# Norms, router and gates between attention and experts: weights centred once, logits from the un-normed sum, a running count, gate arithmetic on GpSimd

**Profiler page.** How to read it: one execution, slowest core, us unless ns; L and a number is a source line. 1 busy time by engine, 2 the same in 40 slices (tenths; PEclk the granted TensorE clock), 3 DMA queues, 4 the chain that set the end, 5 groups by cost and what they waited for, 6 DMA issues and landing times.

```text
span 1369.5 us, 18056 instructions
## 1 busy us (share of the span) xinstructions
PE 1310.8 (96%) x6012; PEld 1080.9 (79%) x6012; DVE 878.5 (64%) x1211; ACT 682.4 (50%) x939; POOL 387.7 (28%) x316
## 2 busy tenths in 40 slices
PE   6999999999999999999998998987999999999995
PEld 5888888888878888888886776776888888888884
DVE  5544444444585444444437847877999999999992
ACT  3333333333334333333326837733787777877772
POOL 2222222222244222222223728611122222222210
PEclk9999999999999999999999999976999999999998
DMA  7222222232213222222300000531446931566312
GB/s 265 103 102 92 92 92 92 98 111 97 92 62 117 98 92 92 92 92 104 107 35 1 1 1 0 187 137 32 139 127 202 307 103 31 185 201 202 84 22 77
DMA packets 51256, 142.57 MB, mean 104 GB/s; under 512 B 4576, under 2 KB 5088, under 8 KB 51168
## 3 DMA queue, kind: packets, MB, share of 16 engines
q1 hardware_dynamic: 45968, 129.53, 26.6%
q0 software_dynamic: 5232, 12.32, 4.7%
HBM read 225.72 MB, written 12.58 MB: 174 GB/s over the span
## 4 chain that ended last, share of the span: by engine, by line
PE 87%; DVE 7%; issue 2%; ACT 2%; DMA 1%; POOLq 0%; POOL 0%; SPq 0%; ACTq 0%; DVEq 0%
PE bank L1314 27%; PE bank L1315 27%; PE bank L1316 27%; PE bank L1322 4%; DVE activated L1071 1%; DVE probT_lo L1078 1%; ACT prob L731 1%; PE bank L1446 1%; DVE stats_b L833 1%; DVE q_o L1011 1%; PE bank L1548 1%; ACT probT_hi L725 0%; PE bank L1447 0%; DMA acc_rows<-x_res,to_row 0%; DVE xn L852 0%
## 5 line engine op out<-in xcount | busy, mean ns | idle before, releaser
L461 POOL TENSOR_TENSOR ctxN_lo<-ctxN_raw,ctxN_hi 128x512 fp32r<-128x512 f32 x128 | 165.7, 1295 | 502.6 <-DVE ctxN_hi L902 502.6
L908 DVE TENSOR_TENSOR hid<-bank,activated 128x512 f32<-128x512 f32 x128 | 88.4, 691 | 278.9 <-ACT activated L610 278.9
L610 ACT ACTIVATE activated<-bank 128x512 f32<-128x512 f32 x128 | 76.6, 598 | 355.1 <-PE bank L1316 355.1
L1314 PE MATMUL bank<-xT_hi,ctxT_lo 128*128 128x512 f32 x512 | 200.4, 391 | 4.3 <-DVE ctxT_lo L895 4.3
L1314 PE MATMUL bank<-ctxN_hi,hidT_lo 128*128 128x512 f32 x512 | 199.9, 390 | 1.0 <-POOL ctxN_lo L461 0.9
L1315 PE MATMUL bank<-xT_lo,ctxT_hi 128*128 128x512 f32 x512 | 199.6, 390 | 0.0
L1316 PE MATMUL bank<-xT_hi,ctxT_hi 128*128 128x512 f32 x512 | 199.6, 390 | 0.0
L1315 PE MATMUL bank<-ctxN_lo,hidT_hi 128*128 128x512 f32 x512 | 199.5, 390 | 0.0
L1316 PE MATMUL bank<-ctxN_hi,hidT_hi 128*128 128x512 f32 x512 | 199.5, 390 | 0.0
L994 DVE TENSOR_TENSOR gu_lo<-raw,gu_hi 128x2048 fp32r<-128x2048 f32 x69 | 156.1, 2289 | 9.6 <-ACT gu_hi L668 6.0
L1314 PE MATMUL bank<-gu_hi,xT_lo 128*128 128x512 f32 x376 | 150.4, 400 | 5.4 <-issue 2.3
(11 more groups left out here) (222 smaller groups left out, 2397.1 us busy)
## 6 DMA issues: line engine op xcount, KB each, us to landing
raw<-in_gate_up SPq DMA_DIRECT2D x69, 1024.0 KB
ctxT_raw<-in_ctx_turned SPq DMA_DIRECT2D x64, 512.0 KB, 3.9
ctxN_raw<-in_ctx_rows SPq DMA_DIRECT2D x64, 512.0 KB, 4.7
wo_raw<-in_gate_up SPq DMA_DIRECT2D x23, 1024.0 KB
xn<-in_down SPq DMA_DIRECT2D x23, 1024.0 KB
x_res<-in_down SPq DMA_DIRECT2D x23, 1024.0 KB
acc_rows<-x_res SPq DMA_DIRECT2D x9, 256.0 KB, 2.2
xn_rows<-xn SPq DMA_DIRECT2D x8, 256.0 KB, 2.0
```

The costliest lines, as they stand in the source:

```text
L461: nc.gpsimd.tensor_tensor(ctxN_lo[:, k % 2, :], ctxN_raw[:, (k // 2) % 2, k % 2, :], f32(ctxN_hi[:, k % 2, :]), ALU.subtract).then_inc(ctx ...
L610: nc.scalar.activation(activated[:, k % 2, :], X1[k % 2][:, :], ACT.Gelu_apprx_tanh).then_inc(gelu_done, 1)
L908: V.tensor_tensor(hid[:, k % 2, :], X1[k % 2][:, :], activated[:, k % 2, :], ALU.mult).then_inc(hid_done, 1)
L1314: nc.tensor.matmul(out_ap, l_lo, r_hi, start=start and i == 0, stop=False)
```

**Old kernel.**

| | before |
|---|---|
| time, median of 3 runs | 1369.21 us |
| profiled execution: its own time, its span | 1371.38 us, 1369.5 us |
| TensorE busy | 1310.8 us (96%) |
| VectorE busy | 878.5 us (64%) |
| ScalarE busy | 682.4 us (50%) |
| GpSimd busy | 387.7 us (28%) |
| mean granted TensorE clock | 0.978 |
| chain that ended last, by engine | PE 87%, DVE 7%, issue 2%, ACT 2%, DMA 1% |

**Reference program.**

```python
# three residual blocks on x (2 x 512 tokens, width 512)
x = x + xattn(layernorm(x), ctx)              # gelu(x ctx^T) * (x ctx^T), times ctx; 8192 context rows for each batch
x = x + attn(layernorm(x), ...)               # layer_norm again, 8 heads of 64, out @ Wo, layer_norm(out, w, b)
x = x + ffn(layernorm(x), ...)                # mixture of 8 experts, 2 of them for each token

# in ffn
logits = x @ router_w.T
m1 = max(scores); mask1 = (m1 - scores) / maximum(abs(scores), m1) > 2 * 0.01
gate1 = softmax(where(mask1, -inf, scores)) at argmax          # the same again without the first expert
h = silu(x @ w_gate[e].T) * (x @ w_up[e].T);  out += gate * (h @ w_down[e].T)
```

**Change tried.** The output weights `wo_raw` are centred over their columns during the cross attention, and the router's weights over the width, so that neither the mean of the output product nor that of the router's input has to be subtracted later. The variance of the output product becomes a mean of squares by ScalarE. The logits are taken from the transposed residual sum itself, without its mean and scale; the scale enters on GpSimd in `gates()`. The logits of the first four tiles move into the last units of the self attention. Ranks come from a running count by a scan on VectorE and two matmuls. The masks and the gates move from VectorE to GpSimd, and the matmuls that tabulate the weights go behind the second gate and up product of the first expert step. `weigh()` stays where it was on VectorE: behind `split_lo(3)`, ahead of the first step's other VectorE work.

```diff
+        LOGIT_AT = UNITS + 6
+
+
+        LAST_POWERS = (("y", 1), ("y", 2), ("c", 1), ("y", 3), ("c", 2), ("y", 4), ("c", 3), ("c", 4))
...
-            for g in range(1, TB + 1):
-                power("y", g)
-                power("c", g)
+            for n, g in LAST_POWERS:
+                power(n, g)
+
+            weight_steps = [0]
+
+            def then(ins):
+                weight_steps[0] += 1
+                ins.then_inc(weight_step, 1)
+                pool.wait_ge(weight_step, weight_steps[0])
+
+            def gates():
+
+                G = nc.gpsimd
+                whole = [P, 2, NT, E]
+                gap, keep, beyond = r_gap[:], r_keep[:], r_limit[:]
+                tops = r_top[:].unsqueeze(3).broadcast_to(whole)
+                scores = logit[:].unsqueeze(1).broadcast_to(whole)
+                share, others = r_tmp[0][:], r_tmp[3][:]
+                shares = share.unsqueeze(1).broadcast_to(whole)
+                pool.wait_ge(tops_ready, 2)
+                then(G.tensor_scalar_mul(share, logit[:], JITTER))
+                then(G.tensor_scalar_mul(r_limit_top[:], r_top[:], JITTER))
+                then(G.tensor_tensor(gap, tops, scores, ALU.subtract))
+                then(G.tensor_tensor(keep, gap, r_limit_top[:].unsqueeze(3).broadcast_to(whole), ALU.subtract))
+                then(G.tensor_scalar(keep, keep, 0.0, None, ALU.is_gt))
+                for op in (ALU.subtract, ALU.add):
+                    then(G.tensor_tensor(beyond, gap, shares, op))
+                    then(G.tensor_scalar(beyond, beyond, 0.0, None, ALU.is_gt))
+                    then(G.tensor_tensor(keep, keep, beyond, ALU.mult))
+                then(G.tensor_scalar(keep, keep, -1.0, 1.0, ALU.mult, ALU.add))
+                pool.wait_ge(hots_ready, 1)
+                then(G.tensor_scalar(others, r_hot[:, 0], -1.0, 1.0, ALU.mult, ALU.add))
+                then(G.tensor_tensor(keep[:, 1], keep[:, 1], others, ALU.mult))
+                then(G.tensor_scalar_max(gap, gap, 0.0))
+                pool.wait_ge(norm_rstd["c"], TB + 1)
+                G.tensor_tensor(gap, gap, rstd["c"][:].unsqueeze(1).unsqueeze(3).broadcast_to(whole), ALU.mult).then_inc(route_gap, 1)
+
+            def weights():
+
+                G = nc.gpsimd
+                keep = r_keep[:]
+                pool.wait_ge(route_exp, 1)
+                then(G.tensor_tensor(keep, keep, r_exp[:], ALU.mult))
+                half, quarter = r_half[:], r_half[:, :, :, 0:2]
+                then(G.tensor_tensor(half, keep[:, :, :, 0:4], keep[:, :, :, 4:8], ALU.add))
+                then(G.tensor_tensor(quarter, half[:, :, :, 0:2], half[:, :, :, 2:4], ALU.add))
+                then(G.tensor_tensor(r_sum[:].unsqueeze(3), quarter[:, :, :, 0:1], quarter[:, :, :, 1:2], ALU.add))
+                flat = r_mult[:].rearrange("p n t -> p (n t)")
+                then(G.tensor_tensor(flat, r_sum[:].rearrange("p n t -> p (n t)"), minus_one[:], ALU.pow))
+                then(G.tensor_copy(pick_hi[:], r_mult[:]))
+                then(G.tensor_tensor(pick_lo[:], r_mult[:], f32(pick_hi[:]), ALU.subtract))
+
+            def place_weights():
+
+                pool.wait_ge(block_in, 1)
+                for f, part in ((2, f32(pick_hi[:])), (3, pick_lo[:])):
+                    nc.gpsimd.tensor_tensor(block_hot[:, :, f, :], f32(block_hot[:, :, 0, :]),
+                                            part.rearrange("p n t -> p (n t)").unsqueeze(2).broadcast_to([P, PICKS, STEP_COLS]),
+                                            ALU.mult).then_inc(weight_in, 1)
+
+            gates()
...
             gather(1)
+            weights()
+            place_weights()
...
+            def y_square(i):
+
+                act.wait_ge(y_done, TB + i + 1)
+                if i >= 1:
+                    act.wait_ge(y_squared, i)
+                nc.scalar.activation(hid[:, 0, :], Y_OF[1][i][:, :], ACT.Square, scale=float(D) ** -0.5,
+                                     accum_out=y_var[:, i:i + 1]).then_inc(y_squared, 1)
+
             split_hi(0)
+            y_square(0)
             split_hi(1)
+            y_square(1)
+            y_square(2)
             xT_hi_tile("c", TB, C_TURN)
-            split_hi(2)
+            y_square(3)
             xT_hi_tile("c", TB + 1, C_TURN)
-            split_hi(3)
             xT_hi_tile("c", TB + 2, C_TURN)
             xT_hi_tile("c", TB + 3, C_TURN)
+            split_hi(2)
+            split_hi(3)
             act.wait_ge(route_gap, 1)
             nc.scalar.activation(r_exp[:], r_gap[:], ACT.Exp, scale=-1.0).then_inc(route_exp, 1)
             xg_hi_step(0)
...
+                elif k == 7:
+                    dve.wait_ge(w_loaded, 48)
+                    V.tensor_reduce(wo_sum[:], wo_raw[:], AX_X, ALU.add).then_inc(wo_centred, 1)
+                elif k == 8:
+                    dve.wait_ge(wo_centred, 1)
+                    V.tensor_scalar_mul(wo_mean[:], wo_sum[:], -1.0 / D).then_inc(wo_centred, 1)
+                elif k == 9:
+                    dve.wait_ge(wo_centred, 2)
+                    for c in range(KD):
+                        V.tensor_scalar_add(wo_raw[:, c, :], wo_raw[:, c, :], wo_mean[:, c:c + 1]).then_inc(wo_centred, 1)
...
+                elif k == 11:
+                    dve.wait_ge(rw_summed, 1)
+                    V.scalar_tensor_tensor(rw_raw[:], RW_SUM[:, 0:E].unsqueeze(1).broadcast_to([P, KD, E]), -1.0 / D, rw_raw[:],
+                                           ALU.mult, ALU.add).then_inc(rw_centred, 1)
...
-                    then(V.tensor_reduce(r_top[:, n, :], score[:], AX_X, ALU.max))
+                    V.tensor_reduce(r_top[:, n, :], score[:], AX_X, ALU.max).then_inc(tops_ready, 1)
+                    dve.wait_ge(tops_ready, n + 1)
 
                     then(V.tensor_tensor(cand[:], score[:], over_experts(r_top[:, n, :]), ALU.is_ge))
                     then(V.tensor_tensor(cand[:], cand[:], ranks, ALU.mult))
                     then(V.tensor_reduce(r_red[:, n, :], cand[:], AX_X, ALU.max))
                     then(V.tensor_tensor(r_hot[:, n], cand[:], over_experts(r_red[:, n, :]), ALU.is_equal))
                     if n == first:
-                        then(V.scalar_tensor_tensor(rest[:], r_hot[:, n], LOWEST, logit[:], ALU.mult, ALU.add))
-
-                V.tensor_tensor(chosen[:], r_hot[:, first], r_hot[:, second], ALU.add).then_inc(rank_in, 1)
-
-                then(V.scalar_tensor_tensor(magnitude[:], logit[:], -1.0, logit[:], ALU.mult, ALU.max))
-                for n in (first, second):
-                    top_b = over_experts(r_top[:, n, :])
-                    then(V.tensor_tensor(r_gap[:, n], top_b, logit[:], ALU.subtract))
-                    then(V.tensor_tensor(limit[:], magnitude[:], top_b, ALU.max))
-                    then(V.scalar_tensor_tensor(r_keep[:, n], limit[:], JITTER, r_gap[:, n], ALU.mult, ALU.is_ge))
-                then(V.tensor_scalar(others[:], r_hot[:, first], -1.0, 1.0, ALU.mult, ALU.add))
-                then(V.tensor_tensor(r_keep[:, second], r_keep[:, second], others[:], ALU.mult))
-                V.tensor_scalar_max(r_gap[:, second], r_gap[:, second], 0.0).then_inc(route_gap, 1)
+                        V.scalar_tensor_tensor(rest[:], r_hot[:, n], LOWEST, logit[:], ALU.mult, ALU.add).then_inc(hots_ready, 1)
+                        dve.wait_ge(hots_ready, 1)
+
+                V.tensor_tensor(chosen[:].rearrange("p e t -> p t e"), r_hot[:, first], r_hot[:, second], ALU.add).then_inc(rank_in, 1)
+                dve.wait_ge(rank_in, 1)
+                V.tensor_tensor_scan(running[:].rearrange("p e t -> p (e t)"), restart[:].rearrange("p e t -> p (e t)"),
+                                     f32(chosen[:]).rearrange("p e t -> p (e t)"), 0.0, ALU.mult, ALU.add).then_inc(running_in, 1)
+                c_norm(TB - 2)
+                c_norm(TB - 1)
...
-                dve.wait_ge(route_exp, 1)
-                then(V.tensor_tensor(r_keep[:], r_keep[:], r_exp[:], ALU.mult))
-                then(V.tensor_reduce(r_sum[:], r_keep[:], AX_X, ALU.add))
-                then(V.reciprocal(r_mult[:], r_sum[:]))
-                then(V.tensor_copy(pick_hi[:], r_mult[:]))
-                then(V.tensor_tensor(pick_lo[:], r_mult[:], f32(pick_hi[:]), ALU.subtract))
-
                 dve.wait_ge(tabled, 1)
                 V.tensor_copy(from_row[:], TABLE[0][:, STEP_COLS:2 * STEP_COLS]).then_inc(from_ready, 1)
-                occupied = f32(block_hot[:, :, 0, :])
-                V.tensor_tensor(block_hot[:, :, 2, :], occupied, picks(f32(pick_hi[:]), STEP_COLS), ALU.mult).then_inc(weight_in, 1)
-                V.tensor_tensor(block_hot[:, :, 3, :], occupied, picks(pick_lo, STEP_COLS), ALU.mult).then_inc(weight_in, 1)
...
-            def y_stat(i):
-                dve.wait_ge(y_done, TB + i + 1)
-                last_stat("y", i, Y_OF[1][i][:, :])
-                last_mean("y", i)
-
-            def y_scale(i):
-                t = TB + i
```

(174 more changed lines are left out.)

**Effect.** Run time stayed within half a per cent, up by 0.26%.

With the change the kernel takes 1375.12 us (median of 20 runs, 1372.27 to 1377.52), and the kernel before, run beside it, 1370.86 us (20 runs, 1368.77 to 1374.82). The ratio over all these runs is 1.0026 with a 95% interval of 1.0018 to 1.0034: slower by about 3.6 us. The two medians alone lie 4.26 us apart; the text goes by the ratios.

The account below looks back on a forecast made before the run. Most of the kernel was taken as TensorE-bound, with savings possible in the bridge between attention and experts. 5 to 7 us less and 6 to 7 us more gave about no change: 1368.7 us, range 1363.5 to 1374.

Parts of the forecast that it names:

- The wait: First expert step: VectorE stops at the row weights until the late tabulation; the second split ends about 5 us later.
- The lower clock behind the wait: First expert step: a longer TensorE pause may cost another 1 to 2 us at half clock.
- The logits 2 to 4 us earlier: Bridge: statistics work moved to ScalarE and half the logits moved into the attention bring the logits 2 to 4 us earlier.
- The price of the logits moved into the attention: Attention's end: the moved logits first cost some 3 us of a busy TensorE, included in the 2 to 4 us.
- The shorter count and ranks: Bridge: the count's eight matmuls (1.72 us) and the rank matmuls shrink to three, worth about 2 us.
- The weights' tabulation off the path: Bridge: 3.61 us of tabulation leaves the path; gather and two splits stand behind it, so about 1 us comes back.
- The sum: Whole kernel: 5 to 7 us less against 6 to 7 us more, about no change, 1368.7 us.
- The way to slower that the prediction named: Bridge: GpSimd's sixteen chained gate operations outlast the row list and delay the gather 4 us, 1374 us; slower 0.28.
- centring the router's weights: Cross attention: centring these weights there adds up to 1 us.

**Why the prediction was wrong.**

The main cause of the slower kernel is a wait in VectorE's program order. The weights' tabulation went behind the second gate and up product of the first expert step, while the reduction of the row weights, which needs it, stayed ahead of all of VectorE's work for that step. VectorE therefore stood still for 11.36 us, its splits for the second step came late, and TensorE began that step 21.60 us after the first expert product and not 16.25 us. With the reduction alone moved behind those splits, the changed kernel's ratio to the kernel before went from 1.0026 to 0.9972. With the late tabulation alone put into the kernel before, that kernel took 1.0039 of its time; with the reduction moved as well, it took its old time (0.9996).

Point by point:

- **The wait, about 5 us: right.** Step 1 came 21.60 - 16.25 = 5.35 us later behind the first expert product. The mechanism was the one forecast, read from the order of VectorE's list: the reduction waits for the late tabulation and holds back the splits behind it.
- **The lower clock behind the wait, another 1 to 2 us: too large.** From the start of step 1 to the end, the changed kernel took 413.67 us and the kernel before 413.29 us, 0.38 us more. The kernel before had also paid for a pause there (a mean granted clock of 0.80 in its stretch from 954 to 960 us). Without the pause the clock is 1.00 there, and the changed kernel takes 412.87 us; three other runs without it, of this kernel or the one before, took 412.92 to 413.28 us. So the pause is worth some 0.4 to 0.8 us behind it.
- **The logits 2 to 4 us earlier, by statistics moved to ScalarE and half the logits moved into the attention: right in size, but one of the two means did nothing that can be seen.** They came 2.43 us earlier, and 2.72 and 3.39 us in two other traces of the same code. The price of the logits moved into the attention was forecast as 3 us; the first output product came 3.97 us later. With these logits alone put back among the last transposes, the sum of the logits still came 2.89 us earlier than before the change, and the two kernels' ratios to the kernel before, 0.9967 and 0.9972, can't be told apart. So the gain does not come from where these logits stand: in the attention they delay the output product, and in the bridge they ran at a granted clock of 0.50. How much the statistics brought alone, no run shows.
- **The shorter count and ranks, about 2 us: right.** The gain grew from 2.43 to 4.61 us between the sum of the logits and the first operation behind the count.
- **The weights' tabulation off the path, about 1 us back: this step failed.** The prediction saw that the row gather and two splits stand behind it, and still counted 1 us. In the kernel before, the tabulation filled a time in which TensorE had to wait for the gathered rows anyway. Moved away alone, it brought the first expert product forward by 0.03 us (62.47 to 62.44 us after the last score product). In the changed kernel 1.42 us were even lost here, since the row list came 4.26 us earlier and the transpose of the rows only 2.84 us: the gather's instruction on GpSimd ran into a VectorE split. VectorE's weight operations, which the change took away, had kept VectorE on small work until 934.23 us, past the start of the gather's instruction at 933.83 us; now a split with 2048 elements a partition stands there, starts 0.54 us ahead of the gather's instruction (929.85 and 930.39 us), and that takes 2.69 us and not 1.03. With the split held back until the gather was out, it took 1.08 us, and the transpose of the rows started 4.62 us after the row list and not 6.02 us (before the change 4.60 us). Between the count and the row list another 0.35 us of the gain (4.61 to 4.26 us) went: one VectorE operation of 128x1024 took 1.48 us beside GpSimd's gate operations and 1.22 us before, but no run isolates that.
- **The sum, 5 to 7 us less against 6 to 7 us more: the first half was mis-sized.** It was 2.84 us less, against 5.35 + 0.38 us more: 2.89 us by the two traces, 3.6 us by the ratio. The forecast of no change lost by the gain, not by the loss. The sum itself was also worked out wrongly: its terms for the loss add up to 6 to 8 us, and the middles of its own two ranges give 0.5 us more, 1369.7 us, where it says 1368.7.
- **The way to slower that the prediction named was not the one.** GpSimd's sixteen gate operations ended at 928.18 us, ahead of the row list at 929.38 us, and did not hold the gather back. The gather was late, but held up by VectorE's split.
- **The level of the kernel before also stood higher.** Its median was 1369.21 us in three runs and 1370.86 us in the twenty beside the change, while the forecast range (to 1374 us) had been laid around the first. The ratio applied to the first would be 1372.8 us.

The lines of the gather, its instruction on GpSimd and the VectorE splits beside it. Before:

```profile
932.83 0.18 DVE L1189 CAST from_row<-bank 128x24 uint32<-128x24 f32 x1 [0.46 <-PE bank L1548]
933.83 1.03 POOL L552 DMA_INDIRECT x_res<-xn_rows,from_row  x1 [22.35 <-DVE from_row L1189]
934.23 4.48 DVE L994 TENSOR_TENSOR gu_lo<-raw,gu_hi 128x2048 fp32r<-128x2048 f32 x2
```

After, with the last of GpSimd's gate operations first:

```profile
927.73 0.45 POOL L619 TENSOR_TENSOR r_gap<-r_gap,rstd_c 128x128 f32<-128x128 f32 x1
929.85 4.48 DVE L1106 TENSOR_TENSOR gu_lo<-raw,gu_hi 128x2048 fp32r<-128x2048 f32 x2
930.39 2.69 POOL L572 DMA_INDIRECT x_res<-xn_rows,from_row  x1 [2.21 <-DVE from_row L1291]
```

What centring the router's weights cost the cross attention (forecast: up to 1 us) can't be told: its eight matmuls took at most 0.256 us each in the trace, on a busy TensorE. The last score product starts at 875.98 to 878.78 us in three traces without the centring and at 876.77 to 878.48 us in four with it.

The Trainium skill, page "SBUF — State Buffer", section "Who interferes with whom", says that a VectorE instruction with two inputs in SBUF contends with a GpSimd instruction that reads SBUF; the page's section "Summary: rules for kernel authors" adds that the one that issues second is blocked until the first has finished. For a split that starts first the trace agrees: it has two such inputs and ended at 932.13 us (929.85 + 2.28), and the gather's instruction ended 0.95 us later, close to the 1.03 us that it took in the kernel before. In the other order no wait is seen: in the kernel before, the split that started 0.40 us behind the gather's instruction took its usual 2.28 us. The section "Who interferes with whom" also infers that such a VectorE operation doesn't hold up the writing of a GpSimd DMA's descriptors; for this indirect gather the measurement says otherwise, 2.70 us beside the split and 1.08 us with the split held back.

**What to carry to other kernels.**

When an operation is moved later on one engine, move what waits for it on every other engine too: engines run their lists in order, and a reduction of 0.21 us that waits holds back all that stands behind it. Work that is "on the path" brings nothing when taken off, if a transfer lands at the same time behind it; look for what the engine would wait for next. And removing small operations from an engine brings its next large one forward, so ask what that one will run beside.

**What the runs showed of the hardware.**

A small GpSimd operation that starts while a VectorE split is running ends, in these traces, only behind that split. The same kind of gather instruction took 1.03 us when it started ahead of the split and 2.69 to 2.88 us when it started 0.24 to 0.54 us behind the start of a split of 128x2048, which takes 2.28 us. A GpSimd addition of 128x32 elements took 0.24 us in the changed kernel with VectorE idle, and 2.17 us beside a split, in the run whose splits were held back until the gather was out; the addition of 128x16 took 0.21 and 2.14 us.

TensorE's logits, 128x16 results, start 0.11 us apart at a granted clock of 1.00 and 0.21 us apart at 0.50.

GpSimd's power operation grows with the columns: 0.55 us for 128x1 and 2.94 us for the reciprocal of 128x16 row sums, in GpSimd's timeline of the changed kernel, which also has the two additions.

```profile
912.77 0.55 POOL L476 TENSOR_TENSOR rstd_c<-var_eps_c,neg_half 128x1 f32<-128x1 f32 x1 [3.83 <-DVE var_eps_c L1312]
...
936.11 0.24 POOL L629 TENSOR_TENSOR r_half<-r_half 128x32 f32<-128x32 f32 x1
936.43 0.21 POOL L630 TENSOR_TENSOR r_sum<-r_half 128x16 f32<-128x16 f32 x1
936.73 2.94 POOL L632 TENSOR_TENSOR r_mult<-r_sum,minus_one 128x16 f32<-128x16 f32 x1
```
